# Preparation and linear attention as one block, written out over batches, three batches in flight on TensorE

### What is the reference?

```python
q = _feature_map(proj(Wq)); k = _feature_map(proj(Wk)); v = proj(Wv)      # elu(x) + 1, 16 heads of 16
kv = einsum('bhtd,bhte->bhde', k, v)
z = 1.0 / (einsum('bhtd,bhd->bht', q, k.sum(axis=2)) + 1e-06)
out = einsum('bhtd,bhde,bht->bhte', q, kv, z)                              # then out @ Wo.T
...
x = _layernorm(x + _L0_attn_ref(x, ...))      # this stage: linear attention
x = _layernorm(x + _L0_xattn_ref(x, ...))     # needs cos and sin of the positions times 64 frequencies
x = _layernorm(x + _L0_ffn_ref(x, ...))       # weights rounded to -1, 0, 1 times their mean magnitude
x = _layernorm(x + _L1_attn_ref(x, ...))      # state space
x = _layernorm(x + _L1_xattn_ref(x, ...))
x = _layernorm(x + _L1_ffn_ref(x, ...))       # weights rounded in the same way
```

### What was edited?

`preparation` is gone as a block. Its loads, its tables and its weight rounding are now pieces inside the steps of the linear attention, which is written out for u = 0 to 18 instead of looped. X comes in four pieces of 2, 2, 4 and 8 batches; TensorE transposes it where it lies, without the copy on GpSimd. In step u TensorE projects batch u, takes the numerator of u - 1, transposes X of u + 1, makes the output of u - 2, then transposes and multiplies the keys of u and transposes the attention of u - 1. The minimum that feeds the exponential moves from VectorE to ScalarE as a Relu of the negated value. The angles are reduced once, in four pieces of 512 columns with eight operations each, and the cosine is taken of pi/2 - |angle|, where before the reduction was done twice over 2048 columns. The scaling of the weights moves to ScalarE, as four Copy activations in steps 10 to 12, and the eight Sin activations come in steps 16 and 17. The norm's semaphores start at 0 instead of at a credit of 1 here. The other stages are unchanged.

```diff
-def linear_attention(nc, env, dram):
+def preparation_and_linear_attention(nc, env, dram):
...
+        norm = Norm(sp_, env, 1, credit=0)
...
-        def sequences(eng, steps):
-
-
-            steps(0, False, True, False)
-            steps(1, True, True, False)
-            with eng.Fori(2, B) as m:
-                steps(m, True, True, True)
-            steps(B, True, False, True)
-            steps(B + 1, False, False, True)
+        def during(eng, steps):
+            for u in range(B + 3):
+                steps(u, lambda b: 0 <= b < B)
+        def of(b):
+            return b + 1
...
+                sp.dma_start(env.ident[:], dram["ident"]).then_inc(ident_in, 16)
+                load_x(0)
                 sp.dma_start(w_qkv[:], dram["la_wqkv"].rearrange("(k p) n -> p k n", p=P)).then_inc(w_in, 16)
-                sp.dma_start(w_o[:], dram["la_wo"].rearrange("(k p) n -> p k n", p=P)).then_inc(w_in, 16)
-                sp.dma_start(diag[:], dram["la_diag"]).then_inc(w_in, 16)
+                sp.dma_start(pos_i[:], dram["positions"]).then_inc(pos_in, 16)
+                sp.dma_start(freq[:], dram["frequencies"]).then_inc(pos_in, 16)
+                sp.dma_start(diag[:], dram["la_diag"]).then_inc(diag_in, 16)
+                load_x(1)
+                sp.dma_start(w_o[:], dram["la_wo"].rearrange("(k p) n -> p k n", p=P)).then_inc(wo_in, 16)
+                load_x(2)
+                load_x(3)
+                for n, raw, landed in zip(names, raws, raw_in):
+                    sp.dma_start(raw[:], dram[n].rearrange("(k p) n -> p k n", p=P)).then_inc(landed, 16)
+                for n, w in env.xa.items():
+                    src = dram[n] if len(w.shape) == 2 else dram[n].rearrange("(k p) n -> p k n", p=P)
+                    sp.dma_start(w, src).then_inc(env.xa_loaded, 16)
...
+                def steps(u, on):
+                    if on(u - 2):
+                        norm.pool_rstd(pool, u - 1, 0)
...
+                def transpose_x(b):
+                    for n, (lo, hi) in enumerate(X_CHUNKS):
+                        if b == lo:
+                            pe.wait_ge(x_in[n], 16)
+                    if b > 0:
+                        pe.wait_ge(s["xT_in"], of(b - 1))
+                    for k in range(KT):
+                        last = pe.transpose(pX[:, k * P:(k + 1) * P], env.X[:, b, k * P:(k + 1) * P], env.ident[:])
+                    last.then_inc(s["xT_ps"], 1)
+                def steps(u, on):
+                    if on(u):
+                        pe.wait_ge(s["xT_in"], of(u))
+                        if u > 0:
+                            pe.wait_ge(s["qk_done"], of(u - 1))
+                            pe.wait_ge(s["v_in"], of(u - 1))
+                            last = pe.matmul(pQK[:, :], xT[:, k * P:(k + 1) * P], w_qkv[:, k, 0:2 * D],
+                                             start=(k == 0), stop=(k == KT - 1))
+                        last.then_inc(s["qk_ps"], 1)
+                        for k in range(KT):
+                            last = pe.matmul(pV[:, 0:D], xT[:, k * P:(k + 1) * P], w_qkv[:, k, 2 * D:3 * D],
+                                             start=(k == 0), stop=(k == KT - 1))
+                        last.then_inc(s["v_ps"], 1)
+                    if on(u - 1):
+                        pe.wait_ge(s["qT_in"], of(u - 1))
+                        pe.wait_ge(s["kv_in"], of(u - 1))
+                        if u > 1:
+                            pe.wait_ge(s["att_done"], of(u - 2))
+                    if on(u + 1):
+                        transpose_x(u + 1)
+                    if on(u - 2):
+                        pe.wait_ge(s["attT_in"], of(u - 2))
+                        if u == 2:
+                            pe.wait_ge(wo_in, 16)
+                        else:
+                            pe.wait_ge(norm.summed, of(u - 3))
+                        if u == 10:
+                            pe.wait_ge(scales_done, 1)
+                    if u == 9:
+                        pe.wait_ge(ones_in, 2)
+                        pe.wait_ge(summed, 8)
+                        pe.wait_ge(norm.summed, of(u - 2))
+                        for half in range(2):
+                            last = pe.matmul(total, ones[:], sums[:, half, :], start=(half == 0), stop=(half == 1))
+                        last.then_inc(totalled, 1)
+                    if on(u):
+                        pe.wait_ge(s["qk_done"], of(u))
+                        pe.wait_ge(s["v_in"], of(u))
+                        if u > 0:
+                            pe.wait_ge(s["qT_in"], of(u - 1))
+                            pe.wait_ge(s["kv_in"], of(u - 1))
+                    if on(u - 1):
+                        pe.wait_ge(s["att_done"], of(u - 1))
+                        if u > 1:
+                            pe.wait_ge(s["attT_in"], of(u - 2))
+                        for k in range(KT):
+                            last = pe.transpose(pA[:, k * P:(k + 1) * P], att[:, k * P:(k + 1) * P], env.ident[:])
+                        last.then_inc(s["attT_ps"], 1)
+                pe.wait_ge(ident_in, 16)
+                transpose_x(0)
+                pe.wait_ge(w_in, 16)
+                during(pe, steps)
...
+                def scale_weights(n):
+                    act.wait_ge(scales_done, 1)
+                    act.activation(raws[n][:], raws[n][:], ACT.Copy, scale=inv[:, n:n + 1]).then_inc(scaled, 1)
...
+                def steps(u, on):
+                    if on(u - 1):
+                        act.wait_ge(s["kv_ps"], of(u - 1))
+                        if u > 1:
+                            act.wait_ge(s["num_ps"], of(u - 2))
+                        act.activation(qT[:], pQ[:, 0:D], ACT.Copy).then_inc(s["qT_in"], 1)
+                    if on(u - 2):
+                        act.wait_ge(s["attT_ps"], of(u - 2))
+                        if u > 2:
+                            act.wait_ge(s["y_ps"], of(u - 3))
+                        act.activation(attT[:], pA[:, 0:D], ACT.Copy).then_inc(s["attT_in"], 1)
+                    if on(u):
+                        act.wait_ge(s["qk_ps"], of(u))
+                        act.activation(low[:], pQK[:, :], ACT.Relu, scale=-1.0).then_inc(s["low_done"], 1)
+                        act.wait_ge(s["low_done"], of(u))
+                        if u > 0:
+                            act.wait_ge(s["qk_done"], of(u - 1))
+                        act.activation(ex[:], low[:], ACT.Exp, scale=-1.0).then_inc(s["exp_done"], 1)
+                        act.wait_ge(s["v_ps"], of(u))
+                        if u > 0:
+                            act.wait_ge(s["kv_ps"], of(u - 1))
                         act.activation(vx[:, :, 0:P], groups(pV[:, 0:D]), ACT.Copy).then_inc(s["v_in"], 1)
+                    if on(u + 1):
+                        copy_x(u + 1)
+                    if u in (10, 11, 12):
+                        scale_weights(u - 10)
+                    if u == 12:
+                        scale_weights(3)
+                    if u == B:
+                        act.wait_ge(reduced, 2 * PIECES)
+                        cosines(0)
+                    if u == B + 1:
+                        cosines(1)
+                        sines_of(0)
+                        sines_of(1)
+                act.wait_ge(ones_in, 2)
+                copy_x(0)
+                during(act, steps)
+                act.wait_ge(sines, 8)
...
+                def angles(first, last):
+                    for n in range(first, last):
+                        piece, at = n // STEPS, n % STEPS
+                        cols = slice(piece * (N // PIECES), (piece + 1) * (N // PIECES))
+                        rows = slice(piece * (2 * B // PIECES), (piece + 1) * (2 * B // PIECES))
+                        r = red[:, cols]
...
+                def sum_weights(n):
+                    raw = raws[n]
+                    dve.wait_ge(raw_in[n], 16)
+                    kh = raw.shape[1] // 2
+                    for half in range(2):
+                        dve.tensor_reduce(sums[:, half, n:n + 1], raw[:, half * kh:(half + 1) * kh, :], AX.XY, ALU.add,
+                                          apply_absolute_value=True).then_inc(summed, 1)
+                def scales():
+                    dve.wait_ge(totalled, 1)
+                    for n, (floor, raw) in enumerate(zip(floors, raws)):
+                        dve.tensor_scalar(env.wscale[:, n:n + 1], total[:, n:n + 1],
+                                          1.0 / (raw.shape[1] * raw.shape[2] * P), floor, ALU.mult, ALU.max)                            .then_inc(step, 1)
+                        count[0] += 1
+                    dve.wait_ge(step, count[0])
+                    dve.reciprocal(inv[:], env.wscale[:]).then_inc(scales_done, 1)
+                def round_weights(n):
+                    dve.wait_ge(scaled, n + 1)
+                    link(dve.tensor_scalar(raws[n][:], raws[n][:], MAGIC, -MAGIC, ALU.add, ALU.add))
```

(158 more changed lines are left out.)

176 lines of the change are left out of this document (23 added, 153 removed).

### What did one profiled run look like?

One profiled execution on the slowest core, in us unless ns is written; L12 is line 12 of the kernel. 1 busy time (PEld: TensorE's weight loads), 2 busy tenths in 40 slices (PEclk: granted clock), 3 DMA queues, 4 the chain that ended last, 5 costly groups with the idle time before them and its releaser, 6 DMA issues. The chain is left out here.

```text
span 2387.7 us, 35820 instructions
## 1 busy us (share of the span) xinstructions
PE 2049.9 (86%) x10013; PEld 1344.6 (56%) x10114; DVE 1689.6 (71%) x3834; ACT 1313.3 (55%) x5001; POOL 1261.8 (53%) x1524
## 2 busy tenths in 40 slices
PE   0776999999999998478989894799999999999995
PEld 0453656666666665255555552366666666666664
DVE  7454666667666766468888863478888878888886
ACT  1223566666666666223333321577777777777773
POOL 0014444445444542246677663277767777777774
PEclk9998999999999999789999997899999999999998
DMA  5000000000000002010000001100000000000000
GB/s 204 0 0 16 5 3 3 3 4 2 2 2 4 2 0 76 1 63 18 27 18 18 1 1 31 47 6 3 6 5 7 5 5 7 5 5 5 5 3 7
DMA packets 30015, 37.34 MB, mean 16 GB/s; under 512 B 3280, under 2 KB 24272, under 8 KB 29264
## 3 DMA queue, kind: packets, MB, share of 16 engines
q1 hardware_dynamic: 29904, 36.11, 4.6%
HBM read 34.00 MB, written 2.10 MB: 15 GB/s over the span
## 5 line engine op out<-in xcount | busy, mean ns | idle before, releaser
L1129 POOL TENSOR_TENSOR ssm_y<-ssm_y,ssm_term 128x512 f32<-128x512 f32 x112 | 141.9, 1267 | 122.1 <-DVE ssm_term L1372 119.9
L1590 POOL TENSOR_TENSOR fa_rs<-fa_rs,all_minus_half 128x4 f32<-128x4 f32 x192 | 197.6, 1029 | 15.0
L1779 ACT ACTIVATE fa_qT<-fa_pH,all_fa_head_vec 128x512 f32<-128x512 f32 x128 | 99.5, 777 | 173.3 <-PE fa_pH L1754 173.3
L1788 ACT ACTIVATE fa_pS<-fa_pS,fa_nb 128x128 f32<-128x128 f32 x512 | 182.6, 392 | 6.4 <-DVE fa_nb L1904 6.4
L1587 POOL TENSOR_TENSOR fa_rs<-fa_ms,all_eps5w 128x4 f32<-128x4 f32 x192 | 44.3, 231 | 244.4 <-ACT fa_q_junk L1772 132.1
L1672 PEld LDWEIGHTS fa_pS<-fa_kT,fa_qT 128*128 128x128 f32 x1024 | 124.0, 191 | 65.0 <-ACT fa_qT L1779 58.0
L1613 POOL TENSOR_TENSOR fa_cat<-fa_ov,fa_om 128x512 bf16<-128x512 f32 x128 | 153.8, 1201 | 5.3
L1604 POOL TENSOR_TENSOR fa_ov<-fa_ob,fa_om 128x512 f32<-128x512 bf16 x128 | 147.8, 1155 | 4.6 <-DVE fa_om L1965 4.6
L1672 PE MATMUL fa_pS<-fa_kT,fa_qT 128*128 128x128 f32 x1024 | 148.2, 288 | 2.4 <-ACT fa_qT L1779 0.9
L456 POOL TENSOR_TENSOR xa_rs<-xa_ms,all_eps 128x4 f32<-128x4 f32 (+1 forms) x65 | 13.6, 208 | 257.1 <-ACT xa_junk L668 257.1
L1920 DVE TENSOR_TENSOR fa_qn<-fa_pJA,fa_rs 128x512 f32<-128x512 f32 x128 | 88.5, 692 | 81.4 <-POOL fa_rs L1590 81.3
(11 more groups left out here) (328 smaller groups left out, 5953.6 us busy)
## 6 DMA issues: line engine op xcount, KB each, us to landing
all_shared_weights<-in_fa_w SPq DMA_DIRECT2D x12, 512.0 KB, 3.7
fa_cat<-in_fa_wproj SPq DMA_DIRECT2D x8, 512.0 KB, 3.8
all_X<-in_x SPq DMA_DIRECT2D x1, 2048.0 KB, 13.4
all_shared_weights<-in_xa_wq SPq DMA_DIRECT2D x1, 2048.0 KB, 13.4
xa_wo<-in_xa_wo SPq DMA_DIRECT2D x1, 2048.0 KB, 18.3
xa_ctxT<-in_ctxT SPq DMA_DIRECT2D x16, 128.0 KB, 2.1
all_shared_weights<-in_fa_wkvx SPq DMA_DIRECT2D x1, 2048.0 KB, 7.8
fa_ctxT<-in_ctxT SPq DMA_DIRECT2D x16, 128.0 KB, 2.1
```

Of the source, the lines that this page charges most:

```text
L1129: pool.tensor_tensor(y[:, side, :], y[:, side, :], term[:, in_turn(side, l), :], ALU.add)\
L1590: pool.tensor_tensor(rs[:, j % 2, cols], rs[:, j % 2, cols], env.mhalf[:, cols], ALU.pow)\
L1788: last = act.activation(four(pS[j % 2])[:, i, :], four(pS[j % 2])[:, i, :], ACT.Exp, bias=nb[:, j % 2, i:i + 1], accum_out=rsum[:, j % 2, ...
```

### How fast was the old version?

| | |
|---|---|
| time, median of 3 runs | 2385.84 us (2385.72 to 2387.81) |
| the profiled execution: its own time / span in the profile | 2389.79 us / 2387.7 us |
| TensorE matmul busy | 2049.9 us (86%) |
| VectorE busy | 1689.6 us (71%) |
| ScalarE busy | 1313.3 us (55%) |
| GpSimd busy | 1261.8 us (53%) |
| mean granted TensorE clock | 0.963 |

### What was expected?

VectorE was taken to bound the steps carrying preparation. Fifteen steps ending near 115 us plus the tail gave a stage end near 127 us, 65 us less than 192.57; less 2 us for semaphores and waits, 2322 us, range 2311 to 2339.

### Did it help?

New time over old: 0.9691, so faster.

The kernel takes 2313.63 us (median of 4 runs, 2311.48 to 2314.88) against 2386.82 us before (2385.72 to 2389.7): 73.2 us less, ratio 0.9691, 95% interval 0.9674 to 0.9707. The profiled execution took 2311.48 us, the lowest of the four; the one before took 2389.79 us, the highest there, so the two traces lie 78.3 us apart.

What follows compares the result with a forecast made beforehand.

Steps and rivals of the forecast that it cites:

- The preparation's front of 60 us goes, and the first weights land near 7.5 us: At the stage's start: 52.37 us of preparation and 8.00 us of block change and loading; first weights and X near 7.5 us.
- The output projection one step later hides the chain through ScalarE and VectorE: In each batch: output moved one step behind its attention, so other batches' matmuls hide the chain; TensorE had stood 1.50 us.
- A plain step takes 5.7 us: In the batches, a step without preparation work: 5.7 us instead of 7.44, with VectorE doing about 3.5 us of it.
- VectorE keeps 31 of its 47.37 us, and a step with a piece takes 6.7 to 7.9 us: In eleven steps: remaining preparation adds 2.3 to 3.3 us of VectorE work each, making VectorE the bound at 6.7 to 7.9 us.
- The fifteenth step ends near 115 us: In the batches: the sum of start, steps with and without preparation, and two low-clock steps puts the fifteenth step's end near 115 us.
- the low clock in the first two: In the first two steps of the batches: they run at the low clock, as the first 19.03 us did before.
- From there the stage ends 12 us later, and 2 us go to the block change and to waits: Tail: eight sines, some 3 us before the last output projection, 6 behind; end near 127 us; 2 us for semaphores and waits.
- Relu and Exp might each force a table load: Strongest slower way: table loads every batch, VectorE's pieces unhidden, about 41 and 31 us more, 2394 us; slower by over 0.2%: 0.02.

### Why was the prediction right, and where its sizes were off?

**The main cause.** The kernel became 73.2 us faster for two reasons. The preparation, under which TensorE had worked 1.25 us in the first 61.60, now runs under the batches; and the batches themselves go in an order that, apart from the pieces of the preparation, no longer makes TensorE wait. Each half was run alone. With the new order but the preparation in front the kernel took 2350.6 us, 38.3 below before; with the preparation inside but the old order 2359.7 us, 29.2 below. The sum is 67.5, and some 6 us more come only with both. The batches are the time from the first projection to the end of the stage: carrying the preparation lengthens them by 14.8 us in the new order (108.2 against 93.4) and by 25.0 in the old one (156.0 against 131.0). Of the difference of 10.2 us, 3.5 are sine tables at the end, which outlast the last normalised batch by 5.7 us in the old order and by 2.2 in the new. A further part goes with TensorE's clock. In the old order a piece of the preparation stretched TensorE's wait ahead of the output projection from 1.28 to 2.11 us, and its granted clock was then 0.50, 1.2 GHz, over the next projection, which took 3.62 us instead of 1.88. Over thirteen steps (a step is one turn of the batches) from the third on the clock was 0.90, and the pieces raised TensorE's busy time by 10.9 us; in the new order it was 0.98 and 5.1 us. How much of these is the clock is not shown.

**"The preparation's front of 60 us goes, and the first weights land near 7.5 us."** Right: the first projection starts at 6.82 us. The identity, two batches of X and the projection weights are asked for first, and the other loads run under the batches.

**"The output projection one step later hides the chain through ScalarE and VectorE."** Right as a mechanism: where TensorE stood 1.50 us in each turn ahead of the output projection, it doesn't wait there in a plain step, one without a piece of the preparation. But this is not the whole of the order's gain, and its share is open. With the preparation in front, the output projection put back and the numerator first in the step again, a step took 6.71 us instead of 5.06 and the kernel 25.8 us more; TensorE then waited 0.59 us for the transposed attention and 0.58 us for the transposed queries that the numerator needs, so the two moves share this price. The prediction named the first of these waits alone. With the minimum alone put back on VectorE, behind the projection of V, and ScalarE copying V ahead of the exponential, a step took 6.02 us, TensorE waited 0.62 us for the keys in each, and the batches were some 16 us longer. Each is enough to keep TensorE waiting, and only without both does it run through. Writing out the loop alone changed nothing: 2390.0 against 2388.9 us.

**"A plain step takes 5.7 us."** This term was mis-sized: it took 5.06 us, and with the preparation in front TensorE was busy in every part of twelve such steps (60.75 of 60.75 us). The prediction had started from 5.4 us of matmul busy per batch, 81.65 us in 112.40. But that was itself too high for a floor, since the busy time of the same matmuls grows with the waits between them, at the full clock each time: 5.06 us per step without a wait, 5.40 with one (the late minimum), 5.53 with two (the output projection and the numerator put back). Each run of matmuls ahead of a wait is counted to the end of its last one, and part of that end is hidden when the next run follows at once: the four matmuls of a first projection are written as 1.88 us long, but the next ones begin 1.72 us after its start (101.47 against 99.75).

**"VectorE keeps 31 of its 47.37 us, and a step with a piece takes 6.7 to 7.9 us."** The amount was nearly right: VectorE is busy 88.3 us in the batches with the preparation inside and 54.6 without, 33.8 us carried. That VectorE is the bound there was right too: TensorE waits for it, 0.76 us for the keys in a step with rounding. The steps were sized too long: those with the three large weight sums took 5.7 to 6.0 us, those with large rounding 6.15, and of the steps with angles from the third on, the longest 7.28. VectorE was busy 5.3 to 5.7 us in the steps with sums or rounding and stood idle 0.4 to 0.5; the prediction's 3.5 us of its own work and 2.3 to 3.3 of a piece leave some 1 us of gaps, which the trace doesn't have.

**"The fifteenth step ends near 115 us."** It ended at 99.75 us. The prediction's terms, eleven steps with a piece at 7.3 us on average, four plain ones and some 4 us for the low clock in the first two, come to 114.8. The nine steps with a piece behind the first two took 56.1 us where 7.3 each makes 65.7, and this is the largest miss, 9.6 us. The first two took 14.95 us where these terms give some 19; the four others were 0.9 us shorter, and the start 0.7 us earlier. One of those four was longer than a plain step for a wait that was not foreseen: in step 9 (the first is 0) the sum of the weights shares a PSUM bank with the output, so TensorE waits for the residual of the step, which VectorE makes last, and the keys wait behind it. That step took 6.58 us instead of 5.07:

```profile
69.65 0.58 PE L278 MATMUL la_pY<-la_sums,la_ones 128*128 128x4 f32 x4 [0.91 <-DVE la_res L478]
```

**"From there the stage ends 12 us later, and 2 us go to the block change and to waits."** From the end of the fifteenth step to the end of the stage it was 15.3 us, so this part was too short, and the two misses partly cancel. The sixteenth batch's own projection step, 4.9 us, stands in it, and the prediction prices only the sines there. The block change took 1.3 us more than before. The last output projection waits 0.85 us for two of the cosines, and the tables end 2.2 us behind the last normalised batch:

```profile
109.22 1.13 PE L270 MATMUL la_pY<-la_w_o,la_attT 128*128 128x256 f32 x4 [0.85 <-ACT la_attT L337]
...
111.14 3.88 ACT L317 ACTIVATE sin<-la_red 128x1024 f32<-128x1024 f32 x4
...
112.40 0.41 DVE L113 TENSOR_SCALAR all_X<-la_res,la_mean_var,la_rstd 128x256 f32<-128x256 f32 x1 [0.66 <-POOL la_rstd L108]
```

**"Relu and Exp might each force a table load."** They do not: on ScalarE the stage has one load at 4.94 us and one at 105.41, ahead of the first cosine. The Trainium skill, "ScalarE: Activation LUTs", section "Table sets: the hidden batching unit", says that cheap functions such as Relu and Copy are in every set; the trace agrees. The price of this slower way, 2394 us, also counted the pieces twice: 31 us for all of them were put on a forecast that already held some 18 us for them (eleven steps at 7.3 instead of 5.7).

In sum, the stage was forecast to end at 127 us and ended at 115.0: the reasons held, the steps had been sized too long by more than the tail had been sized too short. The later stages, forecast unchanged, took 2186.4 us in the trace against 2188.2 before. Between the two traces the stage gained 77.6 us where 65 were forecast; between the medians, which lie 5 us closer together than the two traces, the forecast gain of 63.8 us became 73.2. So 2313.6 us lies near the lower end of the range, 2311.

### What carries over to other kernels?

An engine's busy time in a stage full of waits can overstate its floor; take the pitch of matmuls that follow each other instead (here 5.06 us per batch against 5.4 us of busy time). When a chain through other engines stalls TensorE once per turn, look for all the results that TensorE waits for in that turn: undoing one group of moves or another left 6.0 or 6.7 us, all together gave 5.06. Work moved under another stage is not free, even where its engine has idle time: in the new order VectorE is busy 3.3 of 5.06 us in a plain step, and 33.8 us more on it lengthened the batches by 14.8 us; in the old order it is busy 4.2 of 7.44 us, and the same work cost 25.0.

### What did the hardware show that was not expected?

Where a register loop's code lies can change its time. With the same code in the last attention stage, VectorE's idle time at `fa_nb`, an operation of its loop, without a releaser was 24.3 us in the kernel with the preparation in front and the late minimum on VectorE (five times, up to 5.0 us), 12.2 us in others, and none after 14 one-column memsets ahead of the first batch had moved the code. The kernel became 17.6 us faster, and the packets of the second instruction queue (name, packets, MB, share), first without and then with the memsets, fell from 100 to 75:

```profile
q14 instruction: 100, 0.82, 0.1%
```

```profile
q14 instruction: 75, 0.61, 0.1%
```

The loop has six turns of two batches, so five branches back, as many as there are stalls. The Trainium skill, "Runtime: NRT & Kernel Launch", section "Instruction fetch mechanics", says that a taken branch whose target is outside the pages held forces a fetch before execution goes on; five stalls and the packets of the queue agree, though no run here looks at the fetch itself. Only the 24.3 us form shows in the length of the stretch from the first `fa_nb` to the last, which took 845.6 us, against 828.8 to 830.1 in the kernels with the 12.2 us form and 827.6 to 829.7 in those with none. The kernel before has none and 72 packets; with its first loop written out it has 12.1 us and 99 packets, and took 2390.0 us against 2388.9. So a difference of some 15 us between two such kernels can come from a stage that neither changed, and the end of the changed stage in the trace is the safer measure.

TensorE's clock fell once more inside the new stage. In the fifth batch, after TensorE had waited 1.88 us for `la_qk`, the first projection took 3.25 us instead of 1.88:

```profile
33.81 0.44 PE L287 MATMUL la_pQ<-all_ident,la_qk 128*128 128x128 f32 x2 [1.88 <-DVE la_qk L459]
...
34.91 3.25 PE L243 MATMUL la_pQK<-la_w_qkv,la_xT 128*128 128x512 f32 x4
```

The windows show the granted clock over the projections of the first, second and fifth batch:

```profile
6.82:14.90 8.08, 5.93 (x15) 3.32 (x16) 6.64 (x12) 1.89 (x4) 0.00 (x0) 0.99 1.07 369
15.20:18.40 3.20, 3.20 (x6) 1.36 (x5) 2.83 (x5) 0.38 (x1) 0.00 (x0) 0.53 1.02 386
...
34.91:38.20 3.29, 3.29 (x7) 1.45 (x6) 2.85 (x8) 0.59 (x3) 0.55 (x1) 0.56 0.07 19
```

0.53 and 0.56 are nearly all at 1.2 GHz. The first row doesn't fit its own matmuls: the projection at 6.82 us took 3.78 us, twice the 1.88 us of the upper level, while the record says 0.99. So at the very start of this stage the length of a known matmul is the better witness than the recorded clock.
